# Odd images' residual add moved from GpSimd to accumulating DMAs in a binary-convolution block

## The chip, the cores and the metric

The program runs on one core of a Trainium2 chip. The metric is device time in microseconds of that core, as the median of several executions. A profile comes from one execution of its own; its time and its span stand in the table below.

## What is computed

The input `x` is 32 images of 128 channels and 32 x 32 pixels, float32. Each image is group-normalised (32 groups of four channels), goes through two binary convolutions, and is added back. The reference, cut to what matters:

```python
def _L0_conv_ref(x, w1, gamma1, beta1, mean1, var1, w2, gamma2, beta2, mean2, var2):
    out = _pad(x)                                    # one row below, one column left and right
    out = _conv(bsign(out), bsign(w1))               # 2 x 3 taps, signs of input and weights
    out = jax.nn.relu(_bn(out, gamma1, beta1, mean1, var1))
    out = _pad(out)
    out = _conv(bsign(out), bsign(w2))
    out = _bn(out, gamma2, beta2, mean2, var2) + x   # here x is the normalised image
    return jax.nn.relu(out)
...
x = x + _L0_conv_ref(_gn(x), ...)
```

The last sum is the one this change is about: `x` plus the block's output, 128 x 1024 float32 per image.

## The kernel before

Channels are the partitions. All 32 images stay in SBUF in the tile `xs` (one slot per image, 4 KB per partition), loaded at the start by SyncE. A step `t` of the program works on several images at once, and every engine has its own in-order program, written as a loop over `t`; semaphores tie the engines together.

For image `i`: VectorE takes its moments (`bn_stats`, L362, seven steps ahead) and, once per batch of four images, folds them into group sums (`fold`, L380 to L391). GpSimd turns these into per-image scalars (`scalars`, L639 to L647, and `bias`, L651). ScalarE writes the sign of the normalised image into `planes0` (`sign`, L287). VectorE forms differences of rows with `tensor_tensor` on two SBUF inputs (`differences`, L408): `differences(0, i)` for the first convolution, `differences(1, i)` for the second. TensorE runs a convolution as a shared part (3 matmuls, L730), ScalarE copies ("seeds") that result into the second half of the accumulator (L316), and TensorE adds the part of its own (6 matmuls, L748). The first four images and every fourth one up to image 24 take their first convolution plain, without differences and seed, in 12 matmuls (L708). ScalarE thresholds the first convolution's sum into `planes1` (`threshold`, L302). After the second convolution VectorE writes `u = sums * y_scale + x` (`residual`, L434), ScalarE applies `relu` to `u` in place (L330), and GpSimd adds `u` to `xs` in four quarters of 128 x 256 (`add_input`, L661). SyncE stores the image.

`u` has four slots, so `residual(i)` waits until image `i - 4` is added (`out_ready`, in `residual`). The last five images (27 to 31) are split: GpSimd adds the first half in two quarters, VectorE the second half (`finish`, L457); image 31 is added by VectorE alone.

The order of a step on each engine is written out by hand. At step `t` of the steady part:

- TensorE: shared(0, t), own(1, t-3), shared(1, t-2), own(0, t).
- ScalarE: threshold(t-1), seed(0, t), sign(t+1), seed(1, t-2), relu(t-4).
- VectorE: moments, differences(1, t-1), residual(t-3), moments, differences(0, t+1), with the fold's five small operations spread through every fourth step.
- GpSimd: at every fourth step all ten scalar operations of a batch in a row, then in every step the four quarters of image t-5.
- SyncE: all loads, then the stores in the order of the images.

Of the kernel before, what the change touches and what calls it, by code (L numbers as in the profile page):

```python
# [5 lines left out]
ALU = mybir.AluOpType  # L6
# [15 lines left out]
def bass_preact_binary_conv(nc, x, w, prm, out):  # L22
# [38 lines left out]
    with ExitStack() as ctx:  # L61
# [79 lines left out]
        tail_out = sem("tail_out")  # L141
        stored = sem("stored")
        passed = sem("passed")
# [9 lines left out]
        def folds(b):  # L153

            if isinstance(b, int) and b < len(LAST_CHAIN):
                return FOLD * LAST_CHAIN[b]
            return FOLD * (b + len(CHAINS) - len(LAST_CHAIN))

        def scals(b):

            if isinstance(b, int) and b < len(LAST_CHAIN):
                return SCAL * b + LAST_CHAIN[b] - b
            return SCAL * b + len(CHAINS) - len(LAST_CHAIN)
# [9 lines left out]
        def paired(l, i, j):  # L173

            if l == 0 and isinstance(i, int) and i >= B - BATCH:
                return i + 1 - (NB - 1)
            return i + 1 if l == 1 else (BATCH - 1) * ((i - j) // BATCH) + (j if j >= PLAIN else j + 1)

        def plain(l, i, j, t):

            return l == 0 and (j == PLAIN if t is None else i < BATCH or (j == PLAIN and i < B - BATCH))

        def pass_over(eng, l, semaphore, j):

            if j != PLAIN:
                eng.sem_inc(semaphore[l])

        def added(i):

            if isinstance(i, int) and i >= B - TAIL:  # L190
                return ADDS * (B - TAIL) + (i - (B - TAIL) + 1) * ADDS // HALVES
            return ADDS * (i + 1)

        def bank(l, i, j, t):

            return acc[0 if t is not None and i >= LATE else l][:, j % 2]
# [16 lines left out]
        def seq(lo, hi, step):  # L213

            for t in range(lo, hi):
                step(t, t % BATCH, t)

        def at(d, t, j, tt):
            return t + d, (j + d) % BATCH, tt

        def has(i, t):

            return t is None or 0 <= i < B

        def wait_apart(eng, semaphore, value):

            eng.wait_ge(semaphore, value)
            if not isinstance(value, int):
                eng.sem_inc(passed)
# [3 lines left out]
        def _(sp):  # L233
# [31 lines left out]
        def _(act):  # L265
# [11 lines left out]
            def sign(i, j, t):  # L277

                if not has(i, t):
                    return  # L280
                if t is not None and i < len(LAST_CHAIN) * BATCH:
                    act.wait_ge(scal_step, chain_scals(chain_of(i)) + 1)
                else:
                    act.wait_ge(scal_step, scals((i - j) // BATCH) + 1)
                if t is None or i >= SLOTS[0]:
                    act.wait_ge(conv_done[0], i - SLOTS[0] + 1)
                nc.scalar.activation(even_odd(planes[0][:, j]), by_parity(image(i)), ACT.Sign,  # L287
                                     bias=neg_mean[:, i:i + 1]).then_inc(planes_ready[0], 1)

            def threshold(i, j, t):  # L290

                if not has(i, t):
                    return
                q = j % 2
                act.wait_ge(conv_done[0], i + 1)
                if t is not None and i == 0:
                    act.wait_ge(threshold_ready, 1)
                    act.wait_ge(pads_ready, 2)
                if t is None or i >= 2:
# [5 lines left out]
            def seed(l, i, j, t):  # L305

                if not has(i, t):
                    return
                if plain(l, i, j, t):
                    pass_over(act, l, seeded, j)  # L310
                    return
                if l == 1 and t is not None and i in range(*SEEDS):
                    return
                sums = bank(l, i, j, t)
                act.wait_ge(shared_done[l], paired(l, i, j))
                nc.scalar.copy(sums[:, 1, :], sums[:, 0, :]).then_inc(seeded[l], 1)  # L316

            def relu(i, j, t):

                if not has(i, t):  # L320
                    return
                act.wait_ge(bias_ready, (i - j) // BATCH + 1)
                if t is not None and i == B - 1:
                    for h in range(HALVES):
                        act.wait_ge(tail_u, h + 1)
                        nc.scalar.activation(u[:, j, half(h)], u[:, j, half(h)], ACT.Relu, bias=z_bias[:, i:i + 1],
# [3 lines left out]
                nc.scalar.activation(u[:, j, :], u[:, j, :], ACT.Relu, bias=z_bias[:, i:i + 1],  # L330
                                     scale=rstd[:, i:i + 1]).then_inc(v_ready, 1)

            def step(*now):
                threshold(*at(-1, *now))
                seed(0, *at(0, *now))
                sign(*at(1, *now))
                if now[2] == 0:
                    sign_w2()
                seed(1, *at(-2, *now))
                relu(*at(-4, *now))  # L340

            seq(-1, END, step)

        @block.vector
        def _(dve):
# [6 lines left out]
            def moments(h, i, j, t):  # L352

                if not has(i, t):
                    return
                if t is not None and i == 0 and h == 0:
                    dve.wait_ge(x_half, 16)
                elif h == 0 or (t is not None and i == 0):
                    dve.wait_ge(x_loaded[j], 16 * ((i - j) // BATCH + 1))
                    if t is None or i >= BATCH:  # L360
                        dve.wait_ge(aggr_done, i - BATCH + 1)
                ins = nc.vector.bn_stats(bn6[:, j, h, :], image(i)[:, half(h)])  # L362
# [3 lines left out]
            def aggregate(i, j, t):  # L366

                if not has(i, t):
                    return
                wait_apart(dve, bn_done, i + 1)  # L370
                nc.vector.bn_aggr(stat[:, j:2 * BATCH:BATCH], bn6[:, j].rearrange("p a s -> p (a s)")).then_inc(aggr_done, 1)  # L371

            def fold(n, i, base, gstat_read, c0=0, c1=BATCH):
# [14 lines left out]
                else:  # L388
                    if not isinstance(gstat_read, int) or gstat_read > 0:
# [4 lines left out]
            def differences(l, i, j, t):  # L394

                if not has(i, t):
                    return
                if plain(l, i, j, t):
                    pass_over(dve, l, diffs_ready, j)
                    return  # L400
                q = j % DIFFS[l]
                dve.wait_ge(planes_ready[l], i + 1)
                if t is None or i >= DIFFS[l]:
                    dve.wait_ge(conv_done[l], i - DIFFS[l] + 1)
                flat = planes[l][:, j % SLOTS[l]].rearrange("p r c -> p (r c)")
# [4 lines left out]
            def residual(i, j, t):  # L410

                if not has(i, t):
                    return
                sums = bank(1, i, j, t)
                dve.wait_ge(conv_done[1], i + 1)
                dve.wait_ge(scal_step, scals((i - j) // BATCH) + SCAL)
                if t is None or i >= BATCH:

                    dve.wait_ge(out_ready, added(i - BATCH))
                    if t is not None and i - BATCH >= B - TAIL:  # L420
                        dve.wait_ge(tail_out, i - BATCH - (B - TAIL) + 1)
                if t is not None and i == B - 1:
                    for h in range(HALVES):
                        rows = slice(h * (HR // HALVES), (h + 1) * (HR // HALVES))
                        for e in range(2):
                            ins = nc.vector.scalar_tensor_tensor(
                                out=by_parity(u[:, j, :])[:, e, rows], in0=sums[:, e, :].rearrange("p (r c) -> p r c", c=W)[:, rows],
# [5 lines left out]
                for e in range(2):  # L433
                    ins = nc.vector.scalar_tensor_tensor(  # L434
                        out=by_parity(u[:, j, :])[:, e], in0=sums[:, e, :].rearrange("p (r c) -> p r c", c=W),
# [3 lines left out]
            def late_seed(i, j):  # L439

                sums = bank(1, i, j, i)
# [349 lines left out]
```

## Time and profile before

| | |
|---|---|
| median of 3 runs | 165.23 us (165.12 to 165.42) |
| the profiled execution's own time | 165.17 us |
| its span in the profile | 163.4 us |
| busy: TensorE matmul / VectorE / ScalarE / GpSimd | 141.8 / 146.6 / 133.1 / 135.8 us |
| GpSimd quarters of the add (L661) | 116, 98.6 us busy |
| granted TensorE clock | 0.985 of full speed over the span |

The span is what the profiler saw between the first and the last instruction; 1.77 us of the execution's own time lie outside it. Busy time includes the time in which an instruction has started and is held up by another engine, so that a busy share of nearly 1 on two engines can mean that each holds up the other. Times in the rows below are counted from the span's start.

### The profile page before, as it was taken

The page shows a single profiled execution, that of the slowest core. Times are in us where ns is not written, and L with a number is a line of the kernel's source. Part 1 is how long each engine was busy: PE and PEld are TensorE (multiplying, and loading weights), DVE is VectorE, ACT ScalarE, POOL GpSimd, SP SyncE. Part 2 cuts the span into 40 slices and gives each one's busy share as a digit, 9 for nine tenths or more (in the row PEclk, how much of TensorE's full clock was granted, in tenths as well). Part 3 has the DMA queues.
Part 4 walks back from the last instruction along what each step waited for, and adds up shares of the span by engine and source line. Part 5 has one row for each costly group of instructions (what it writes and reads, how often), then busy time and mean ns, then how long its engine had stood idle before and what let it go on. Part 6 is the DMA issues. An engine that isn't in the chain of part 4 may idle for free.

```text
span 163.4 us, 2363 instructions
## 1 busy us (share of the span) xinstructions
PE 141.8 (87%) x625; PEld 59.6 (36%) x625; DVE 146.6 (90%) x288; ACT 133.1 (81%) x150; POOL 135.8 (83%) x232
## 2 busy tenths in 40 slices
PE   7676999799999999998999899999999976999500
PEld 2223444244344434443444244433444332344100
DVE  3599999999999999999999999999997839986990
ACT  3347757899979998999799989999799995769730
POOL 1754524927999899998999899989999899999990
PEclk9999999999999999999999999999999999999985
DMA  5999999999995503333143303540333306333577
GB/s 154 354 414 403 410 395 398 365 388 400 400 411 228 217 19 130 128 128 128 77 169 142 128 0 129 207 180 6 128 130 128 128 0 251 138 128 128 198 292 281
DMA packets 10524, 34.49 MB, mean 211 GB/s; under 512 B 1296, under 2 KB 1296, under 8 KB 10512
## 3 DMA queue, kind: packets, MB, share of 16 engines
q1 hardware_dynamic: 10368, 34.35, 53.5%
q8 instruction: 5, 0.08, 0.2%
q14 instruction: 7, 0.06, 0.1%
q10 hardware_dynamic: 144, 0.00, 0.0%
HBM read 17.57 MB, written 16.78 MB: 210 GB/s over the span
## 4 chain that ended last, share of the span: by engine, by line
POOL 72%; DVE 12%; issue 5%; DMA 3%; PE 2%; ACT 1%; SPq 1%; POOLq 1%; DVEq 0%
POOL xs L661 58%; DVE bn L362 6%; POOL rstd L644 4%; DMA xs<-x 3%; DVE u L434 2%; POOL z_bias L651 2%; PE acc L708 2%; POOL neg_mean L639 2%; DVE diffs L408 1%; POOL gtmp L643 1%; POOL mean_shift L647 1%; POOL y_scale L646 1%; POOL gtmp L642 1%; POOL gtmp L640 1%; POOL gtmp L645 1%
## 5 line engine op out<-in xcount | busy, mean ns | idle before, releaser
L661 POOL TENSOR_TENSOR xs<-xs,u 128x256 f32<-128x256 f32 x116 | 98.6, 887 | 0.0
L748 PE MATMUL acc<-diffs,w_sign 128*128 128x512 bf16 x324 | 80.0, 383 | 4.7 <-DVE acc L443 2.5
L748 PEld LDWEIGHTS acc<-diffs,w_sign 128*128 128x128 bf16 x324 | 30.7, 97 | 47.0 <-DVE diffs L408 6.1
L408 DVE TENSOR_TENSOR diffs<-planes 128x1088 bf16<-128x1088 bf16 x54 | 44.1, 819 | 2.9 <-ACT planes L302 2.8
L730 PE MATMUL acc<-planes,w_sum 128*128 128x512 bf16 x162 | 44.5, 383 | 1.7 <-DVE u L434 1.7
L434 DVE SCALAR_TENSOR_TENSOR u<-acc,y_scale,xs 128x512 f32<-128x512 f32 x62 | 43.2, 737 | 2.9 <-POOL xs L661 2.8
L362 DVE BATCH_NORM_STATS2 bn<-xs 128x6 f32<-128x512 f32 x64 | 41.5, 673 | 3.1 <-DMA xs<-x 3.1
L302 ACT ACTIVATE planes<-acc,th_bias 128x1024 bf16<-128x1024 f32 x32 | 35.5, 1109 | 5.3 <-PE acc L748 3.5
L287 ACT ACTIVATE planes<-xs,neg_mean 128x1024 bf16<-128x1024 f32 x32 | 36.8, 1151 | 3.2 <-POOL neg_mean L599 2.4
L330 ACT ACTIVATE u<-u,z_bias,rstd 128x1024 f32<-128x1024 f32 x31 | 38.4, 1240 | 0.8 <-DVE u L434 0.8
L316 ACT COPY acc<-acc 128x512 f32<-128x512 f32 x50 | 29.4, 588 | 8.9 <-PE acc L730 8.9
L708 PE MATMUL acc<-planes,w_sign 128*128 128x512 bf16 x120 | 29.1, 383 | 4.0 <-ACT planes L287 4.0
L730 PEld LDWEIGHTS acc<-planes,w_sum 128*128 128x128 bf16 x162 | 15.4, 97 | 22.7 <-ACT planes L302 2.6
L708 PEld LDWEIGHTS acc<-planes,w_sign 128*128 128x128 bf16 x120 | 11.4, 97 | 19.1 <-ACT planes L287 2.5
L639 POOL TENSOR_TENSOR neg_mean<-gstat,neg_share 128x4 f32<-128x4 f32 (+1 forms) x8 | 3.0, 378 | 9.6 <-DVE gstat L391 9.6
L644 POOL TENSOR_TENSOR rstd<-gtmp,neg_half 128x4 f32<-128x4 f32 x8 | 8.2, 1027 | 0.7
L691 PE MATMUL acc<-warm 128*128 128x512 bf16 x16 | 5.4, 509 | 1.2 <-DVE warm L346 1.2
L371 DVE BATCH_NORM_AGGREGATE stat<-bn 128x2 f32<-128x12 f32 x32 | 6.2, 194 | 0.2
L457 DVE TENSOR_TENSOR xs<-xs,u 128x512 f32<-128x512 f32 x6 | 5.3, 900 | 1.0 <-ACT u L330 1.0
L383 DVE TENSOR_TENSOR stat<-stat,mean_sq 128x4 f32<-128x4 f32 (+2 forms) x11 | 4.4, 396 | 0.2
L651 POOL TENSOR_TENSOR z_bias<-mean_shift,z_shift 128x4 f32<-128x4 f32 x8 | 3.8, 478 | 0.6
L268 ACT ACTIVATE w_sign<-w_raw 128x768 bf16<-128x768 f32 x1 | 0.8, 842 | 4.1 <-DMA w_raw<-w 4.1
(59 smaller groups left out, 45.8 us busy)
## 6 DMA issues: line engine op xcount, KB each, us to landing
xs<-x SPq DMA_DIRECT2D x31, 512.0 KB, 5.3
out<-xs SPq DMA_DIRECT2D x27, 512.0 KB, 2.6
out<-xs SPq DMA_DIRECT2D x10, 256.0 KB, 2.3
w_raw<-w SPq DMA_DIRECT2D x2, 384.0 KB, 6.3
xs<-x SPq DMA_DIRECT2D x2, 256.0 KB, 2.9
prm_sb<-prm ACTq DMA_DIRECT2D x1, 4.0 KB, 2.9
```

Source lines behind the costliest of these rows:

```text
L287: nc.scalar.activation(even_odd(planes[0][:, j]), by_parity(image(i)), ACT.Sign, bias=neg_mean[:, i:i + 1]).then_inc(planes_ready[0], 1)
L302: nc.scalar.activation(even_odd(planes[1][:, q]), acc[0][:, q].rearrange("p e (r c) -> p e r c", c=W), ACT.Sign, bias=th_bias[:]).then_inc ...
L316: nc.scalar.copy(sums[:, 1, :], sums[:, 0, :]).then_inc(seeded[l], 1)
L330: nc.scalar.activation(u[:, j, :], u[:, j, :], ACT.Relu, bias=z_bias[:, i:i + 1], scale=rstd[:, i:i + 1]).then_inc(v_ready, 1)
L362: ins = nc.vector.bn_stats(bn6[:, j, h, :], image(i)[:, half(h)])
L408: nc.vector.tensor_tensor(diffs[l][:, q].rearrange("p e r c -> p e (r c)"), even, odd, ALU.subtract).then_inc(diffs_ready[l], 1)
L434: ins = nc.vector.scalar_tensor_tensor(out=by_parity(u[:, j, :])[:, e], in0=sums[:, e, :].rearrange("p (r c) -> p r c", c=W), scalar=y_sca ...
L644: done(nc.gpsimd.tensor_tensor(rstd[:, cols], var_eps, neg_half[:], ALU.pow))
L661: nc.gpsimd.tensor_tensor(xi, xi, u[:, j, half(h, ADDS)], ALU.add).then_inc(out_ready, 1)
L708: ins = nc.tensor.matmul(acc[0][:, j % 2, e, :], w_sign[:, 0, g * KW + k, :], row[:, :, k:k + W], start=(g + k == 0), stop=(g == 1 and k = ...
L730: ins = nc.tensor.matmul(sums[:, 0, :], w_sum[:, l, k, :], planes[l][:, j % SLOTS[l], EROWS:EROWS + HR, k:k + W], start=(k == 0), stop=(k ...
L748: ins = nc.tensor.matmul(sums[:, e, :], w_sign[:, l, e * KW + k, :], diffs[l][:, q, e, :, k:k + W], start=False, stop=(k == KW - 1), skip_ ...
```

## The change

The thirteen odd images below image 27 are no longer added by GpSimd's own instructions. GpSimd issues one DMA per such image that adds `u` onto `xs` in SBUF (`accum_op=ALU.add`), once `relu` has written `u`. VectorE's `residual` four images on and SyncE's store wait for that DMA's semaphore instead of `out_ready`.

Even images are still added by GpSimd, but two quarters in one step and two in the next. Each pair waits for `diffs_ready[1]`: until VectorE's `differences(1, t-1)`, the first difference of that step, is through. The nine scalars and the bias of a batch are spread over four steps.

The rest of the diff takes a second and third index argument out of the helpers. TensorE's and ScalarE's instructions and their order stay as they were, and so does VectorE's order.

```diff
+        def by_dma(i):
+
+            return i % 2 == 1 and i < B - TAIL
...
+        def wait_added(eng, i):
+
+            if by_dma(i):
+                eng.wait_ge(x_added[i % BATCH], 16 * (i // BATCH + 1))
+            else:
+                eng.wait_ge(out_ready, added(i))
...
             for i in range(B - TAIL):
-                sp.wait_ge(out_ready, added(i))
+                wait_added(sp, i)
                 sp.dma_start(out_dram[i], xs[:, i, :]).then_inc(stored, 16)
...
-                    dve.wait_ge(out_ready, added(i - BATCH))
...
+                    wait_added(dve, i - BATCH)
...
+            def add_by_dma(i):
+
+                if has(i) and by_dma(i):
+                    pool.wait_ge(v_ready, i + 1)
+                    pool.dma_start(image(i), u[:, i % BATCH, :], accum_op=ALU.add).then_inc(x_added[i % BATCH], 16)
+
+            def add_input(i, h0, h1, diffs_done):
+
+                if not 0 <= i < B - 1 or by_dma(i):
+                    return
+                tail = i >= B - TAIL
+                if tail:
+                    h1 = min(h1, ADDS // HALVES)
+                else:
+                    pool.wait_ge(diffs_ready[1], diffs_done)
+                if h0 == 0:
+                    pool.wait_ge(v_ready, i + 1)
...
-            def step(t, j, tt):
-                now = (t, j, tt)
+            for t in range(END + 1):
+                b = (t + 2) // BATCH
+                spread = 2 <= b < NB
                 if t == BATCH - 1:
...
-                elif j == 2 and BATCH < t and t + 2 < B:
-                    scalars(t + 2, (t + 2) // BATCH)
-                    bias(t + 2)
-                if tt is None or t - 5 < B - 1:
-                    add_input(*at(-5, *now))
...
+                if spread and t % BATCH == 2:
+                    scalars(b, 0, 1)
+                add_by_dma(t - 5)
+                if t % 2 == 0:
+                    add_input(t - 6, 2, ADDS, min(t, B))
+                add_input(t - 5, 0, 2, min(t, B))
+                if spread and t % BATCH == 3:
+                    scalars(b, 1, 4)
+                elif spread and t % BATCH == 0:
+                    scalars(b, 4, 6)
+                elif spread and t % BATCH == 1:
+                    scalars(b, 6, SCAL)
+                    bias(b)
```

GpSimd before, at the start of one cycle of four images in the steady part: the scalars of a batch, then the quarters of image 1 (the word behind each row names the semaphores it waits for; `v_ready` counts the finished `relu`s):

```order
L639 TENSOR_TENSOR neg_mean<-gstat,neg_share 128x4 [waits fold_step]
L640 TENSOR_SCALAR gtmp<-gstat 128x4 [waits scal_step]
L641 TENSOR_TENSOR gtmp<-neg_mean 128x4 [waits scal_step]
L642 TENSOR_TENSOR gtmp<-gtmp 128x4 [waits scal_step]
L643 TENSOR_SCALAR gtmp<-gtmp 128x4 [waits scal_step]
L644 TENSOR_TENSOR rstd<-gtmp,neg_half 128x4 [waits scal_step]
L645 TENSOR_TENSOR gtmp<-gtmp,rstd 128x4 [waits scal_step]
L646 TENSOR_TENSOR y_scale<-gtmp,half_scale 128x4 [waits scal_step]
L647 TENSOR_TENSOR mean_shift<-neg_mean,rstd 128x4 [waits scal_step]
L651 TENSOR_TENSOR z_bias<-mean_shift,z_shift 128x4 [waits scal_step]
L661 TENSOR_TENSOR xs<-xs,u 128x256 [waits v_ready]
L661 TENSOR_TENSOR xs<-xs,u 128x256 x3
```

GpSimd now, from the same kind of place on (the row that begins with `DMA` is the accumulating transfer):

```order
L610 TENSOR_TENSOR neg_mean<-gstat,neg_share 128x4 [waits fold_step]
L643 DMA xs<-u 128x1024 [waits v_ready,scal_step]
L658 TENSOR_TENSOR xs<-xs,u 128x256 [waits diffs_ready1]
L658 TENSOR_TENSOR xs<-xs,u 128x256
L658 TENSOR_TENSOR xs<-xs,u 128x256 [waits v_ready,diffs_ready1]
L658 TENSOR_TENSOR xs<-xs,u 128x256
L612 TENSOR_SCALAR gtmp<-gstat 128x4
L614 TENSOR_TENSOR gtmp<-neg_mean 128x4 [waits scal_step]
L616 TENSOR_TENSOR gtmp<-gtmp 128x4 [waits scal_step]
L643 DMA xs<-u 128x1024 [waits v_ready,scal_step]
L658 TENSOR_TENSOR xs<-xs,u 128x256 [waits diffs_ready1]
L658 TENSOR_TENSOR xs<-xs,u 128x256
```

Only `neg_mean`, which ScalarE's signs wait for, still stands at the head; in a cycle of four images there are eight quarters in four pairs and two DMAs where sixteen quarters stood.

VectorE before, at the residual of an odd image in the same part of the program (`out_ready` counts GpSimd's quarters):

```order
L371 BN_AGGR stat<-bn 128x2 [waits bn_done]
L408 TENSOR_TENSOR diffs<-planes 128x1088 [waits conv_done1,planes_ready1]
L434 SCALAR_TENSOR_TENSOR u<-acc,y_scale,xs 128x16x32 [waits out_ready,scal_step,conv_done1]
L434 SCALAR_TENSOR_TENSOR u<-acc,y_scale,xs 128x16x32
L362 BN_STATS bn<-xs 128x6
```

VectorE now, at the same place (`x_added3` is the semaphore of the DMAs of every fourth image):

```order
L352 BN_AGGR stat<-bn 128x2 [waits bn_done]
L388 TENSOR_TENSOR diffs<-planes 128x1088 [waits conv_done1,planes_ready1]
L414 SCALAR_TENSOR_TENSOR u<-acc,y_scale,xs 128x16x32 [waits x_added3,scal_step,conv_done1]
L414 SCALAR_TENSOR_TENSOR u<-acc,y_scale,xs 128x16x32
L343 BN_STATS bn<-xs 128x6
```

Nothing moved here; the wait is on the DMA's landing in place of GpSimd's fourth quarter.

## Rows read from the trace of the kernel before

**Rows 1.** The page's chain that ended last: shares of the span by engine.

```profile
POOL 72%; DVE 12%; issue 5%; DMA 3%; PE 2%; ACT 1%; SPq 1%; POOLq 1%; DVEq 0%
```

**Rows 2.** Busy time by stretch: PE, PEld, DVE, ACT, POOL; clock, DMA share, GB/s.

```profile
59.88:77.34 17.46, 16.86 (x76) 7.15 (x75) 17.39 (x33) 16.82 (x20) 16.73 (x28) 1.00 0.30 121
```

**Rows 3.** VectorE's groups in 59.88 to 77.34: shapes, count, busy us, mean ns.

```profile
L408 DVE TENSOR_TENSOR diffs<-planes 128x1088 bf16<-128x1088 bf16 x7 | 5.9, 843 | 0.0
L383 DVE TENSOR_TENSOR stat<-stat,mean_sq 128x4 f32<-128x4 f32 x1 | 0.7, 681 | 0.0
L380 DVE TENSOR_TENSOR mean_sq<-stat 128x4 f32<-128x4 f32 x1 | 0.5, 535 | 0.0
```

**Rows 4.** GpSimd's groups in 59.88 to 77.34.

```profile
L661 POOL TENSOR_TENSOR xs<-xs,u 128x256 f32<-128x256 f32 x17 | 13.7, 844 | 0.0
L651 POOL TENSOR_TENSOR z_bias<-mean_shift,z_shift 128x4 f32<-128x4 f32 x2 | 1.3, 666 | 0.2
L639 POOL TENSOR_TENSOR neg_mean<-gstat,neg_share 128x4 f32<-128x4 f32 x1 | 0.7, 681 | 0.0
```

**Rows 5.** VectorE in order of time: start, us, line, operation [idle before <-releaser].

```profile
33.77 0.16 DVE L380 TENSOR_TENSOR mean_sq<-stat 128x4 f32<-128x4 f32 x1
...
72.22 1.22 DVE L408 TENSOR_TENSOR diffs<-planes 128x1088 bf16<-128x1088 bf16 x1
...
75.28 0.70 DVE L408 TENSOR_TENSOR diffs<-planes 128x1088 bf16<-128x1088 bf16 x1
```

**Rows 6.** GpSimd in order of time, single instructions.

```profile
61.89 0.73 POOL L661 TENSOR_TENSOR xs<-xs,u 128x256 f32<-128x256 f32 x1
...
62.58 1.21 POOL L661 TENSOR_TENSOR xs<-xs,u 128x256 f32<-128x256 f32 x1
...
55.20 0.20 POOL L639 TENSOR_TENSOR neg_mean<-gstat,neg_share 128x4 f32<-128x4 f32 x1
```

**Rows 7.** TensorE in order of time: first matmuls of steps 8, 24, 25, 28, 30.

```profile
42.83 1.49 PE L708 MATMUL acc<-planes,w_sign 128*128 128x512 bf16 x6
...
112.29 1.49 PE L708 MATMUL acc<-planes,w_sign 128*128 128x512 bf16 x6
...
116.92 0.82 PE L730 MATMUL acc<-planes,w_sum 128*128 128x512 bf16 x3
...
128.92 0.82 PE L730 MATMUL acc<-planes,w_sum 128*128 128x512 bf16 x3
...
139.69 0.82 PE L730 MATMUL acc<-planes,w_sum 128*128 128x512 bf16 x3
```

**Rows 8.** ScalarE in order of time: thresholds, the relu of image 9, a late seed.

```profile
65.04 1.11 ACT L302 ACTIVATE planes<-acc,th_bias 128x1024 bf16<-128x1024 f32 x1
...
68.12 1.24 ACT L330 ACTIVATE u<-u,z_bias,rstd 128x1024 f32<-128x1024 f32 x1
69.27 1.10 ACT L302 ACTIVATE planes<-acc,th_bias 128x1024 bf16<-128x1024 f32 x1
...
77.71 1.11 ACT L302 ACTIVATE planes<-acc,th_bias 128x1024 bf16<-128x1024 f32 x1
...
80.88 0.57 ACT L316 COPY acc<-acc 128x512 f32<-128x512 f32 x1 [1.02 <-PE acc L730]
...
82.50 1.11 ACT L302 ACTIVATE planes<-acc,th_bias 128x1024 bf16<-128x1024 f32 x1
```

**Rows 9.** VectorE in order of time: the residuals of images 13 and 25.

```profile
80.59 1.40 DVE L434 SCALAR_TENSOR_TENSOR u<-acc,y_scale,xs 128x512 f32<-128x512 f32 x2
...
134.22 1.41 DVE L434 SCALAR_TENSOR_TENSOR u<-acc,y_scale,xs 128x512 f32<-128x512 f32 x2 [2.77 <-POOL xs L661]
```

**Rows 10.** The end: GpSimd's last quarter, VectorE's last add, SyncE's last two issues.

```profile
158.41 1.17 POOL L661 TENSOR_TENSOR xs<-xs,u 128x256 f32<-128x256 f32 x1
157.79 1.21 DVE L457 TENSOR_TENSOR xs<-xs,u 128x512 f32<-128x512 f32 x1
159.98 0.92 SPq L257 DMA_DIRECT2D out<-xs  x2
```

**Rows 11.** SyncE's store line L249: issue ns, then us from issue to landing.

```profile
L249 SPq DMA_DIRECT2D out<-xs x27: 332/332/432, 43.4 to 151.7; - x27
DMA to landing us min/median/max: 2.6/2.6/6.0
```

More of the change, by code:

```diff
@@ L211, in by_parity, with has @@
             return rows.rearrange("p (r e c) -> p e r c", e=2, c=W)
[L213 to L229, printed above, removed]
+        def has(i):
+            return 0 <= i < B
         END = B + 4
@@ L329, in relu @@
                 act.wait_ge(u_ready, i + 1)
-                nc.scalar.activation(u[:, j, :], u[:, j, :], ACT.Relu, bias=z_bias[:, i:i + 1],
+                nc.scalar.activation(u[:, i % BATCH, :], u[:, i % BATCH, :], ACT.Relu, bias=z_bias[:, i:i + 1],
                                      scale=rstd[:, i:i + 1]).then_inc(v_ready, 1)
[L333 to L337, printed above, removed]
+            for t in range(-1, END):
+                threshold(t - 1)
+                seed(0, t)
+                sign(t + 1)
+                if t == 0:
                     sign_w2()
-                seed(1, *at(-2, *now))
-                relu(*at(-4, *now))
-            seq(-1, END, step)
+                seed(1, t - 2)
+                relu(t - 4)
         @block.vector
@@ L543, in step @@
                     fold(2, *chain)
-                if tt == B + 2:
+                if t == B + 2:
                     finish(B - 3)
-                residual(*at(-3, *now))
-                if tt is not None and t - 2 in range(*SEEDS):
-                    late_seed(*at(-2, *now)[:2])
+                residual(t - 3)
+                if t - 2 in range(*SEEDS):
+                    late_seed(t - 2)
                 if folding:
@@ L551, in step @@
                 else:
-                    moments(1, *at(AHEAD, *now))
-                differences(0, *at(1, *now))
+                    moments(1, t + AHEAD)
+                differences(0, t + 1)
                 if folding:
                     fold(4, *chain)
-                    moments(1, *at(AHEAD, *now))
-                if tt is not None and B - TAIL <= t - 4 < B - 3:
+                    moments(1, t + AHEAD)
+                if B - TAIL <= t - 4 < B - 3:
                     finish(t - 4)
-                if tt == B + 3:
+                if t == B + 3:
                     finish(B - 1)
-            seq(0, END, step)
+            for t in range(END):
+                step(t)
         @block.gpsimd
@@ L663, in _ @@
-            scalars(0, 0, CHAINS[2][0])
+                    nc.gpsimd.tensor_tensor(xi, xi, u[:, i % BATCH, half(h, ADDS)], ALU.add).then_inc(out_ready, 1)
+            scalars(0, 0, SCAL, CHAINS[2][0])
             first_neg_mean(3)
```

290 lines of the change are left out of this document (137 added, 153 removed).

## The prediction

> **What bounds the kernel now.** I read the chain that ended last first: GpSimd holds 72% of the span [rows 1]. The steady part comes next, in stretches of one cycle (four images, 17.46 us). There GpSimd is busy for 16.73 us, and its ten small operations leave only the gaps between them; VectorE is busy for 17.39 us [rows 2]. Two engines without idle time at once look like two bounds, but a good part of both sums is one engine standing in the other's way. On VectorE a difference takes 0.70 us or less where it is undisturbed and 1.22 us where it is not [rows 5], and 0.843 us in the mean of the cycle [rows 3]; the fold's two small `tensor_tensor` take 0.535 and 0.681 us [rows 3] against 0.16 us early on [rows 5]. On GpSimd a quarter takes 0.73 or 1.21 us [rows 6], 0.844 us in the mean, and `neg_mean` 0.681 us [rows 4] against 0.20 [rows 6]. All of these instructions read two SBUF operands; moments and residuals, with one, never vary. So the trace shows each of the two engines starting an instruction and being held until the other's ends.
>
> Without that, VectorE would need 17.39 - 7 x (0.843 - 0.70) - (0.535 - 0.16) - (0.681 - 0.16) = 15.5 us per cycle. GpSimd, without the lost time of its quarters (16 x 0.114 = 1.8), of `neg_mean` and of the bias (0.5 each), would need about 13.9 us and its gaps. What would be late next is TensorE: step 24, a plain one of 21 matmuls, takes 116.92 - 112.29 = 4.63 us without a gap, 0.2205 us per matmul, so a cycle of 75 matmuls needs 16.54 us [rows 7]. ScalarE needs 4.23 us in a step (65.04 to 69.27); in the plain step 4.79 us less a wait of 1.02, so 3.77; per cycle 3 x 4.23 + 3.77 = 16.46 us [rows 8]. The kernel is therefore close to balanced, and the most that GpSimd can give back in a cycle is about 0.85 us.
>
> **The change, part by part.** *Thirteen images leave GpSimd.* 52 quarters at 0.844 us are 43.9 us of GpSimd's time [rows 4], 6.8 us per cycle. Left are eight quarters at 0.73 (5.8 us), the small operations (16.73 - 16 x 0.844 = 3.2 us) and some 0.7 us of gaps: 9.7 us and two DMA issues. GpSimd stops being a bound if an issue holds it for less than (16.65 - 9.7) / 2 = 3.5 us.
>
> *What an issue costs GpSimd.* No row shows it. From below, SyncE's issue of the same size takes 0.33 us [rows 11]; from above, GpSimd might be held until the transfer has landed, 2.6 to 6.0 us for a store of that size [rows 11]. I take 1 us, an estimate three times SyncE's row, as issuing only queues work and no engine here waits for its own store; both ends stay in the range.
>
> *What the transfer takes.* It reads `u` and the old `xs` and writes `xs`. The nearest rows are the stores of the same 512 KB: 2.6 us to landing in the median, 6.0 at worst [rows 11]. Half as much again or twice that gives 4 to 12 us, and I take 5.2, twice the median, because the DMA engines are busy for 0.30 of a steady cycle [rows 2]. What it may take: `relu` of image 9 ends at 68.12 + 1.24 = 69.36 [rows 8] and the residual of image 13, which needs that slot of `u`, starts at 80.59 [rows 9], so there are 11.2 us, about 10 once the cycle is shorter and the issue has had its turn. At 1 + 5.2 us it is hidden; the cover is three steps of the four-slot ring. By the Trainium skill, "DMA: Bandwidth & Descriptors", section "Anatomy of one DMA", a GpSimd-issued copy takes about 2.0 us plus its bytes over 436 GB/s; as an estimate that makes 3.2 us here, and by it alone the late transfer below would have next to no chance. No run has shown such a DMA here, so the rival keeps its chance.
>
> *The hold.* Each pair waits for the first difference of its step. Behind that difference VectorE has the residual (1.40 us [rows 9], one SBUF operand) and a `bn_stats` before the next difference; a pair of 2 x 0.73 us fits there. Queued behind a waiting pair on GpSimd are the scalars of that step and the next image's DMA; those who wait for it are the residual of the fourth image on and the store. The second pair begins one step after the first, some 4 us, and ends about a step before that residual: no cost. If the cover goes, a pair that reaches the second difference costs VectorE up to 1.22 - 0.70 = 0.5 us.
>
> *Spread scalars.* `neg_mean` stays at the head, so signs are no later. The rest comes up to three steps later and is needed by a residual two steps after that. A scalar may still hold a difference, up to 0.5 us per cycle; VectorE's new idle time, 16.65 - 15.5 = 1.1 us per cycle, covers it.
>
> *Order on TensorE, ScalarE, VectorE* is untouched, so nothing is added there.
>
> **The sum.** Between the starts of steps 8 and 24 a cycle takes (112.29 - 42.83) / 4 = 17.37 us [rows 7]. Steps 24 to 27 already show what TensorE does when VectorE is relieved (its moments end there): 128.92 - 112.29 = 16.63 us [rows 7]. Since VectorE keeps its moments in the cycles before, I take 16.75: 4 x 0.62 = 2.5 us. Steps 28 and 29 take 139.69 - 128.92 = 10.77 us for 36 matmuls, which need 7.94 [rows 7]; in them the backlog on GpSimd comes due, as the residual of image 25 waits 2.77 us for a quarter [rows 9]. Without the backlog I take 8.2: 2.6 us. At the end GpSimd's last quarter ends at 158.41 + 1.17 = 159.58, and three store issues follow, the last starting about 160.4 [rows 10]. Without the backlog VectorE's last add, 159.0 today and held up by those quarters, ends near 158.3 and is followed by one issue: up to 1.9 us, of which I take 1.5, because some adds of both engines still meet there. Together 6.6 us off the profiled execution's own 165.17 us: 158.6. That execution is 0.06 us below the median, so the two are treated as one.
>
> **Rivals.** *The plain step decides (A).* Every cycle ScalarE waits 1.02 us for TensorE in the plain step [rows 8]. If that wait stays, a cycle is three ScalarE steps and one TensorE step, 3 x 4.23 + 4.63 = 17.3 us, and only the backlog and the end are saved: 165.17 - 0.3 - 2.6 - 1.5 = 160.8. For it speaks that the wait is there in every cycle; against it that steps 24 to 27 ran at 16.63, and that ScalarE may fall a microsecond behind TensorE, which hides the wait.
>
> *Issues hold GpSimd for about 3 us (B).* Then GpSimd needs 9.7 + 6 = 15.7 us per cycle, pairs reach the second difference, and VectorE loses two times 0.5 us: 16.5 us for an in-order engine beside one at 16.54. I put such a cycle at 17.1, so 1.1 us saved there, and 0.5 us less at the end: 165.17 - 1.1 - 2.6 - 1.0 = 160.5. For it: differences do hold up GpSimd's instructions [rows 6]. The Trainium skill, "SBUF — State Buffer", section "SBUF: two separate sides", states a rule of that kind: descriptors issued by GpSimd cannot be written while VectorE runs in a two-port mode, and a DMA of 620 ns then takes 3100.
>
> *The transfer lands late (slower).* If issue and transfer together exceed some 10 us, each residual of an odd image is late by the excess, once per cycle of the ring. At 12 us plus 1, the excess is 3: cycles of 19.6 us, 5 x (19.6 - 17.4) = 11 us more, less the 4.1 of backlog and end: about 172. It turns slower than now when the excess passes 1.5 us, at about 11.5 us in all. For it stands the worst store row, 6.0 us, in the time of the loads; against it the DMA engines' 0.30 share later.
>
> *Nothing changes*: VectorE's 15.5 is wrong and it remains the bound. The same instruction at 0.70 and 1.22 us speaks against it.
>
> **How the numbers follow.** Forecast 0.60 (157.2 to 160.0), A 0.15, B 0.10, late transfer 0.11, nothing 0.04. The best case takes 16.54 in each cycle, 7.94 for the two steps and 1.9 at the end: 3.3 + 2.8 + 1.9 = 8.0, so 157.2; quieter early steps may give 0.4 more, 156.8. The upper end takes in A and B with a late start: 163. Outside are most of the late transfer, "nothing", and little else. Within 0.2% (0.33 us, about what can be measured here) I put 0.03; faster 0.86; slower 0.11.
>
> **What would show it.** Right: differences at 0.67 to 0.71 us throughout, quarters at 0.73, GpSimd idle for a third of a cycle, TensorE's cycle at 16.6 to 16.9 and its gaps gone, no wait of a residual for GpSimd near step 28, and a last store that follows VectorE. Wrong: a GpSimd DMA row of over 3 us (B), the 1.02 us wait before the seed still there (A), residuals of odd images waiting for a DMA (late transfer).

## The result, and the profile after

The changed kernel takes 159.93 us in the median of 4 runs (159.56 to 160.17), the kernel before 165.18 beside it: a ratio of 0.968 (0.966 to 0.971). The forecast was 158.6, its range 156.8 to 163.0. The profiled execution took 160.17 us with a span of 158.3. Here and below, a median and its range take in every execution, a ratio only those within 1.5% of the kernel's fastest, which matters for e3 and e6 alone.

Page of the changed kernel: engines, the chain that ended last, the groups that the prediction spoke of, the accumulating DMAs.

```profile
PE 141.0 (89%) x625; PEld 60.2 (38%) x625; DVE 136.9 (86%) x288; ACT 133.2 (84%) x150; POOL 96.4 (61%) x193
PE 44%; DVE 17%; DMA 16%; POOL 10%; issue 6%; ACT 3%; SPq 1%; POOLq 1%; DVEq 0%; ACTq 0%
L658 POOL TENSOR_TENSOR xs<-xs,u 128x256 f32<-128x256 f32 x64 | 48.7, 803 | 32.5 <-DVE diffs L388 26.9
L388 DVE TENSOR_TENSOR diffs<-planes 128x1088 bf16<-128x1088 bf16 x54 | 38.4, 712 | 7.0 <-ACT planes L286 7.0
L643 POOL DMA_DIRECT2D xs<-u x13 | 12.2, 938 | 4.4 <-POOL neg_mean L610 1.8
```

GpSimd held 72% of the chain before [rows 1]; now TensorE holds 44% and GpSimd 10%. A difference takes 0.712 us in the mean, close to its undisturbed 0.70 [rows 5]. GpSimd waits 26.9 us for differences: that is the hold.

Busy time of two cycles, columns as in [rows 2]:

```profile
60.02:76.89 16.87, 16.70 (x76) 7.22 (x75) 15.51 (x33) 16.44 (x20) 10.75 (x21) 1.00 0.82 232
93.52:110.14 16.62, 16.62 (x76) 7.23 (x75) 15.67 (x33) 16.43 (x20) 11.18 (x21) 1.00 0.66 192
```

TensorE in order of time, the first matmuls of steps 8, 24, 28 and 30, which answer to [rows 7]:

```profile
43.14 1.49 PE L712 MATMUL acc<-planes,w_sign 128*128 128x512 bf16 x6
...
110.14 1.49 PE L712 MATMUL acc<-planes,w_sign 128*128 128x512 bf16 x6
...
126.77 0.82 PE L733 MATMUL acc<-planes,w_sum 128*128 128x512 bf16 x3
...
134.93 0.83 PE L733 MATMUL acc<-planes,w_sum 128*128 128x512 bf16 x3
```

From these the 5.1 us between the spans come out, after minus before:

| stretch | before | after | difference |
|---|---|---|---|
| start to step 8 | 42.83 | 43.14 | +0.31 |
| steps 8 to 23, four cycles | 69.46 | 67.00 | -2.46 |
| steps 24 to 27 | 16.63 | 16.63 | 0.00 |
| steps 28 and 29 | 10.77 | 8.16 | -2.61 |
| step 30 to the end of the span | 23.71 | 23.37 | -0.34 |

VectorE is busy for 15.5 and 15.7 us of these two cycles, TensorE nearly throughout, and a late cycle takes 16.62 or 16.63. The first two took 16.88 and 16.87, since two DMAs landed late in the time of the loads: those of images 1 and 5, over 9 us after their issue. From 30 to 60 us the DMA engines are busy all the time (a share of 1.00, 345 GB/s); from 70 to 140 us the share is 0.67, and these DMAs land after 4.5 to 4.7 us. The issue for image 1 and the two residuals that waited (GpSimd and VectorE in order of time):

```profile
37.95 1.12 POOL L643 DMA_DIRECT2D xs<-u  x1 [0.33 <-POOL neg_mean L610]
...
47.56 1.41 DVE L414 SCALAR_TENSOR_TENSOR u<-acc,y_scale,xs 128x512 f32<-128x512 f32 x2 [1.30 <-DMA xs<-u]
...
64.43 1.41 DVE L414 SCALAR_TENSOR_TENSOR u<-acc,y_scale,xs 128x512 f32<-128x512 f32 x2 [1.29 <-DMA xs<-u]
```

The line of the accumulating DMA, issue to landing, over the whole run:

```profile
DMA to landing us min/median/max: 4.5/4.6/9.5
```

The end in order of time, which answers to [rows 10]: GpSimd waits 2.85 us for the last difference of all, at 144.50, and then has ten quarters in a row until 145.31 + 9.23 = 154.54.

```profile
144.50 0.73 DVE L388 TENSOR_TENSOR diffs<-planes 128x1088 bf16<-128x1088 bf16 x1 [0.32 <-ACT planes L286]
...
145.31 9.23 POOL L658 TENSOR_TENSOR xs<-xs,u 128x256 f32<-128x256 f32 x10 [2.85 <-DVE diffs L388]
...
151.73 2.23 DVE L437 TENSOR_TENSOR xs<-xs,u 128x512 f32<-128x512 f32 x2
```

### The profile page after: what moved, and what is told of

Same layout as the page of the kernel before. It is cut to its first block, busy times and chain, and to the rows that moved or that the text cites. A ratio compares the mean times of both kernels' runs of the same rounds, so it can differ in the third digit from the quotient of the medians.

```text
span 158.3 us, 2341 instructions
## 1 busy us (share of the span) xinstructions
PE 141.0 (89%) x625; PEld 60.2 (38%) x625; DVE 136.9 (86%) x288; ACT 133.2 (84%) x150; POOL 96.4 (61%) x193
## 4 chain that ended last, share of the span: by engine, by line
PE 44%; DVE 17%; DMA 16%; POOL 10%; issue 6%; ACT 3%; SPq 1%; POOLq 1%; DVEq 0%; ACTq 0%
PE acc L751 25%; PE acc L733 13%; DMA xs<-u 12%; POOL xs L658 7%; PE acc L712 7%; DVE bn L343 7%; DVE u L414 4%; DMA xs<-x 4%; DVE diffs L388 3%; ACT planes L286 1%; DVE stat L352 1%; ACT u L313 1%; ACT planes L271 1%; POOLq L61 1%; POOL rstd L620 1%
## 5 line engine op out<-in xcount | busy, mean ns | idle before, releaser
L658 POOL TENSOR_TENSOR xs<-xs,u 128x256 f32<-128x256 f32 x64 | 48.7, 803 | 32.5 <-DVE diffs L388 26.9
L388 DVE TENSOR_TENSOR diffs<-planes 128x1088 bf16<-128x1088 bf16 x54 | 38.4, 712 | 7.0 <-ACT planes L286 7.0
L733 PEld LDWEIGHTS acc<-planes,w_sum 128*128 128x128 bf16 x162 | 15.7, 98 | 21.0 <-issue 2.0
L643 POOL DMA_DIRECT2D xs<-u x13 | 12.2, 938 | 4.4 <-POOL neg_mean L610 1.8
L620 POOL TENSOR_TENSOR rstd<-gtmp,neg_half 128x4 f32<-128x4 f32 x8 | 9.3, 1158 | 0.7
L610 POOL TENSOR_TENSOR neg_mean<-gstat,neg_share 128x4 f32<-128x4 f32 (+1 forms) x8 | 1.6, 199 | 7.1 <-DVE gstat L372 7.1
L624 POOL TENSOR_TENSOR y_scale<-gtmp,half_scale 128x4 f32<-128x4 f32 x8 | 3.7, 462 | 0.6
```

What stands on the lines that cost most here:

```text
L388: nc.vector.tensor_tensor(diffs[l][:, q].rearrange("p e r c -> p e (r c)"), even, odd, ALU.subtract).then_inc(diffs_ready[l], 1)
L643: pool.dma_start(image(i), u[:, i % BATCH, :], accum_op=ALU.add).then_inc(x_added[i % BATCH], 16)
L658: nc.gpsimd.tensor_tensor(xi, xi, u[:, i % BATCH, half(h, ADDS)], ALU.add).then_inc(out_ready, 1)
L733: ins = nc.tensor.matmul(sums[:, 0, :], w_sum[:, l, k, :], planes[l][:, i % SLOTS[l], EROWS:EROWS + HR, k:k + W], start=(k == 0), stop=(k ...
```

## The experiments

Each ratio is against the kernel before on the same chip. Diffs are against the changed kernel.

### The end: e1_tail_free

```diff
-                else:
+                elif diffs_done < B:
                     pool.wait_ge(diffs_ready[1], diffs_done)
```

> Edit: the changed kernel, but the second pair of image 26 no longer waits for the last difference (every other hold stays). Theory 'held tail': in the changed kernel GpSimd waits from about 142.5 to 145.3 us for differences(1, 31) and then has ten quarters in a row, the last ending at 154.5 us; freed, that pair starts at about 142.5, GpSimd follows relu through images 27 to 30, its last quarter ends near 151.5 and VectorE's last add ends the kernel: 1.2 to 1.6 us less, 158.3 to 158.7 us. Rival 'the end is bound by TensorE and VectorE': no change, 159.6 to 160.2 us.

157.48 us (156.62 to 158.09), ratio 0.954 (0.950 to 0.958). The end of its GpSimd and VectorE in order of time:

```profile
140.99 7.01 POOL L658 TENSOR_TENSOR xs<-xs,u 128x256 f32<-128x256 f32 x8 [2.49 <-DVE diffs L388]
...
148.22 3.78 POOL L658 TENSOR_TENSOR xs<-xs,u 128x256 f32<-128x256 f32 x4 [0.22 <-ACT u L313]
...
153.09 0.69 DVE L437 TENSOR_TENSOR xs<-xs,u 128x512 f32<-128x512 f32 x1 [0.28 <-ACT u L309]
```

GpSimd is done at 152.00 and VectorE adds last, as the prediction had wanted of the change itself. Between the ratios lie 0.014 x 165.2 = 2.3 us, more than was expected. One wait on one pair had cost the whole end. This version beats both kernels.

### The hold: e2_no_hold

```diff
-                else:
-                    pool.wait_ge(diffs_ready[1], diffs_done)
```

> Edit: the changed kernel with no pair waiting for a difference at all. Theory 'the hold buys little': VectorE has about 1.1 us per cycle to spare beside TensorE, so blocked differences (mean back to 0.75 to 0.85 us) stay hidden and only the freed tail shows: 158.4 to 159.2 us, TensorE's cycle still 16.6 to 16.9 us. Rival 'the hold keeps TensorE fed': a cycle of 17.0 to 17.3 us, 160 to 161.5 us in spite of the freed tail.

165.48 us (164.70 to 166.16), ratio 1.002 (1.000 to 1.005): without the hold nothing is left of the gain. TensorE's cycle is 18.24 us, VectorE is busy for 18.17 of it. This row of VectorE is there once in every cycle (55.14, 73.38, 91.62, 109.86), with GpSimd around it:

```profile
91.01 0.94 POOL L643 DMA_DIRECT2D xs<-u  x1 [0.30 <-POOL neg_mean L610]
...
91.62 2.38 DVE L388 TENSOR_TENSOR diffs<-planes 128x1088 bf16<-128x1088 bf16 x1
91.69 3.57 POOL L656 TENSOR_TENSOR xs<-xs,u 128x256 f32<-128x256 f32 x4
```

The difference started first, by 0.07 us, while the issue was still running (to 91.95), and yet ended at 94.00, after two of the quarters. Before the change a difference that met GpSimd took 1.22 us [rows 5]. Both expectations are missed: the hold is worth 165.48 - 159.93 = 5.5 us. That is net of what it costs at the end, which e2 frees as well; against e1, which frees the end alone, its worth is 165.48 - 157.48 = 8.0 us.

### The DMAs alone: e3_dma_alone

```diff
-                if spread and t % BATCH == 2:
-                    scalars(b, 0, 1)
+                elif t % BATCH == 2 and 2 <= b < NB:
+                    scalars(b, 0, SCAL)
+                    bias(b)
                 add_by_dma(t - 5)
-                if t % 2 == 0:
-                    add_input(t - 6, 2, ADDS, min(t, B))
-                add_input(t - 5, 0, 2, min(t, B))
...
+                add_input(t - 5, 0, ADDS, 0)
```

(The hold is out, too.)

> Edit: only the first part of the change: odd images by DMA, even images in four quarters in one step as before, scalars in one block as before, no hold. Theory 'the relief of GpSimd is what counts': cycle of 16.6 to 17.0 us, total 158.5 to 160.2 us. Rival 'the hold and the spreading carry a good part': four quarters in a row meet two differences of VectorE and the block of scalars delays the transfers: cycle of 17.1 us or more, 161 to 163 us.

173.76 us (169.87 to 178.94); the ratio is 1.033 (1.026 to 1.040). GpSimd has 52 quarters less, and the kernel is slower than before. No theory had that. The profile is of the longest execution, so its sizes aren't carried to the others, but the event of e2 is in it, once in every cycle (63.49, 83.12, 102.76, 122.38), and larger: with four quarters in a row behind the issue the difference ends after all four.

```profile
63.22 0.94 POOL L643 DMA_DIRECT2D xs<-u  x1
...
63.49 4.07 DVE L388 TENSOR_TENSOR diffs<-planes 128x1088 bf16<-128x1088 bf16 x1
63.90 3.06 POOL L656 TENSOR_TENSOR xs<-xs,u 128x256 f32<-128x256 f32 x4
```

### The odd adds left out: e4_odd_left_out and e9_no_hold_odd_out

```diff
                     pool.wait_ge(v_ready, i + 1)
-                    pool.dma_start(image(i), u[:, i % BATCH, :], accum_op=ALU.add).then_inc(x_added[i % BATCH], 16)
+                    nc.gpsimd.memset(left_out[:], 0.0).then_inc(x_added[i % BATCH], 16)
```

> Edit: the changed kernel with the add of the thirteen odd images left out; GpSimd sets one small column and signals in the place of the transfer, so the output lacks these sums. Theory 'the transfers cost only their two late landings': residuals 7 and 9 no longer wait 1.3 us each, two cycles fall from 16.88 to 16.63, total 159.2 to 159.6 us. Rival 'the extra DMA traffic slows more than that' (loads, stores, end): 157.5 to 158.8 us.

159.18 us (158.56 to 159.76), ratio 0.9645 (0.961 to 0.968): all thirteen DMAs together cost about 0.004 x 165 = 0.6 us, near what the two late landings account for (twice 0.25; the first two cycles here take 16.63 and 16.62). The two intervals overlap, so the 0.6 is no firm size. (The expectation calls the first residual that waits 7; by the rows it is that of image 5.)

e9 is the same edit without the hold:

> The version without any hold (e2, 165.5 us, a cycle of 18.24) once more, with the adds of the thirteen odd images left out: in the place of each DMA GpSimd writes one number to a scratch tile. In e2 one difference per cycle took 2.38 us; it began beside a DMA issue and ended after two quarters. Theory 'the DMA issue ahead of the quarters lets two of them pass': without the DMA that difference takes 1.2 to 1.3 us like the others that meet a quarter, the cycle falls by about 1.1 us to 17.1, and the total to 160 to 161. Rival 'four quarters in a row without the hold do it, whatever is ahead of them': the 2.4 us row stays, cycle 18.2, total 164 to 165.5.

156.76 us (156.65 to 157.02), ratio 0.9505 (0.947 to 0.954), a cycle of 16.63: the 2.4 us row is gone and the time fell further than the theory asked. A difference that now meets a pair, behind the one-number write:

```profile
69.73 0.10 POOL L644 MEMSET left_out<- 128x1 f32 x1
69.78 2.01 POOL L657 TENSOR_TENSOR xs<-xs,u 128x256 f32<-128x256 f32 x2
...
70.53 0.67 DVE L389 TENSOR_TENSOR diffs<-planes 128x1088 bf16<-128x1088 bf16 x1
```

Here the difference goes between the two quarters (2.01 us for the pair instead of 1.41), and GpSimd, which has time, is the one that loses. Beside e4 this also shows what the hold is worth without any issue: the 0.014 between the two ratios is what e1 found for the end, and the cycle is 16.63 in both, so nothing is left for the steady part.

### Issue or transfer: e12_tiny_dma

Without the hold, and

```diff
-                    pool.dma_start(image(i), u[:, i % BATCH, :], accum_op=ALU.add).then_inc(x_added[i % BATCH], 16)
+                    pool.dma_start(image(i)[:, 0:1], u[:, i % BATCH, 0:1], accum_op=ALU.add).then_inc(x_added[i % BATCH], 16)
```

> e2 (no hold) once more, each accumulating DMA cut to the first of an image's 1024 columns (128 pieces of 4 bytes instead of 4096); the other columns of the odd images get no sum. The issue on GpSimd stays, in its place, and the transfer all but goes. With the whole DMA e2 took 165.5 us and a cycle of 18.24; with none (e9) 156.8 and 16.63. Theory 'the issue does it' (some 0.9 us of GpSimd right ahead of the quarters, which puts two of them ahead of a difference): the difference of 2.4 us is back once per cycle, cycle 17.8 to 18.3, 163 to 165.5 us. Rival 'the 512 KB do it' (the transfer into and out of SBUF, or a residual that waits for its landing): 157 to 159 us.

165.35 us (164.84 to 166.07), ratio 1.001 (0.998 to 1.004), cycles of 18.25 and 18.21 us, and the row is back:

```profile
72.62 0.94 POOL L643 DMA_DIRECT2D xs<-u  x1 [0.30 <-POOL neg_mean L610]
...
73.23 2.38 DVE L388 TENSOR_TENSOR diffs<-planes 128x1088 bf16<-128x1088 bf16 x1
73.31 3.58 POOL L656 TENSOR_TENSOR xs<-xs,u 128x256 f32<-128x256 f32 x4
```

So it is the issue on GpSimd, not the 512 KB. The four cells, as ratios:

| | DMAs | DMA cut to 4 bytes a partition | odd adds left out |
|---|---|---|---|
| hold | 0.968 | | 0.9645 |
| no hold | 1.002 | 1.001 | 0.9505 |

In the changed kernel the same issue stands beside a difference and does no harm, because the quarters behind it wait (VectorE and GpSimd in order of time):

```profile
87.53 0.94 POOL L643 DMA_DIRECT2D xs<-u  x1 [0.30 <-POOL neg_mean L610]
...
87.77 0.67 DVE L388 TENSOR_TENSOR diffs<-planes 128x1088 bf16<-128x1088 bf16 x1
...
88.53 1.41 POOL L658 TENSOR_TENSOR xs<-xs,u 128x256 f32<-128x256 f32 x2
```

Why a difference that started first loses to two quarters behind an issue, and to one elsewhere, stays open; so does whether the issue acts by itself or by putting the quarters 0.9 us later.

### The hold without the DMAs: e5_hold_alone

On top of e1:

```diff
-            return i % 2 == 1 and i < B - TAIL
+            return False
...
-                if t % 2 == 0:
-                    add_input(t - 6, 2, ADDS, min(t, B))
-                add_input(t - 5, 0, 2, min(t, B))
+                add_input(t - 5, 0, ADDS, min(t, B))
```

> Built on the version without the hold of image 26's second pair (e1). No accumulating DMA: GpSimd adds the odd images too, so every image has its four quarters in one step, right after that step's first difference; scalars stay spread. GpSimd then needs 16 quarters x 0.73 = 11.7 us and some 3.2 us of small operations a cycle, 14.9 of 16.6. Theory 'the hold does the work': the first difference of each step is free, the second meets the end of the four quarters and loses up to 0.5 us; cycle 17.0 to 17.4 and 161 to 164 us, so that it is faster than before without any DMA. Rival 'the hold is worth nothing unless two thirds of GpSimd's work is gone': GpSimd waits for the difference, falls behind, and the residuals wait for it; over 165 us.

168.29 us (167.67 to 168.44), ratio 1.017 (1.010 to 1.023). The first two cycles after step 8 were 17.02 and 16.96 us, as the theory had it; then 18.54 and 17.39. The rival had the total, and half of the reason: GpSimd falls behind, and others wait for scalars that are queued behind its quarters. But from 60 to 131 us it never waits for a difference, as the rival had thought; it simply has too much to do, and is busy for 17.66 of the 18.54 us. Two of the waits for its scalars, later on:

```profile
130.53 1.41 DVE L414 SCALAR_TENSOR_TENSOR u<-acc,y_scale,xs 128x512 f32<-128x512 f32 x2 [1.39 <-POOL mean_shift L626]
130.67 0.20 POOL L610 TENSOR_TENSOR neg_mean<-gstat,neg_share 128x4 f32<-128x4 f32 x1
130.90 1.15 ACT L271 ACTIVATE planes<-xs,neg_mean 128x1024 bf16<-128x1024 f32 x1 [2.04 <-POOL neg_mean L610]
```

### The scalars: e6_no_spread and e10_block_behind

e6, on top of e1 (the three spread calls are out):

```diff
                 if spread and t % BATCH == 2:
-                    scalars(b, 0, 1)
+                    scalars(b, 0, SCAL)
+                    bias(b)
                 add_by_dma(t - 5)
```

> Built on e1. The scalars of a batch stand in one block again (nine and the bias in a row in every fourth step, ahead of that step's DMA and pairs); DMA and hold stay. Theory 'spread is cover only': the block delays that step's pairs by some 2 us, past the gap behind the first difference, and some small operations meet differences; 0.5 to 1.5 us slower than e1, 158 to 159 us. Rival 'VectorE has idle time enough': no change, 157 to 158.

167.15 us (165.69 to 169.74), ratio 1.009 (1.005 to 1.012): some 9 us slower than e1, and both theories missed. The profile is of an execution of 169.29 us, among the longest, so its sizes aren't carried to the others; the order of events is plain in it. All ten scalars run from 37.55 to 42.22; only then come that step's DMA and the second pair of the image before:

```profile
42.27 1.12 POOL L643 DMA_DIRECT2D xs<-u  x1
...
43.15 3.05 POOL L658 TENSOR_TENSOR xs<-xs,u 128x256 f32<-128x256 f32 x4
...
44.97 1.41 DVE L414 SCALAR_TENSOR_TENSOR u<-acc,y_scale,xs 128x512 f32<-128x512 f32 x2 [1.78 <-POOL xs L658]
...
51.93 1.41 DVE L414 SCALAR_TENSOR_TENSOR u<-acc,y_scale,xs 128x512 f32<-128x512 f32 x2 [3.66 <-DMA xs<-u]
```

One residual waits for the pair, the next odd one for the DMA. Later the block brings back the event of e2 in spite of the hold, in three cycles of four (63.63, 98.61, 116.15): issue and pair now come so late that they meet the first difference of the next step, and the pair waits only for that of its own.

```profile
63.35 0.94 POOL L643 DMA_DIRECT2D xs<-u  x1
...
63.63 2.72 DVE L388 TENSOR_TENSOR diffs<-planes 128x1088 bf16<-128x1088 bf16 x1
64.04 1.71 POOL L658 TENSOR_TENSOR xs<-xs,u 128x256 f32<-128x256 f32 x2
```

e10 keeps the block but moves it behind the two, `neg_mean` apart:

```diff
                 add_input(t - 5, 0, 2, min(t, B))
-                if spread and t % BATCH == 3:
-                    scalars(b, 1, 4)
-                elif spread and t % BATCH == 0:
-                    scalars(b, 4, 6)
-                elif spread and t % BATCH == 1:
-                    scalars(b, 6, SCAL)
+                if spread and t % BATCH == 2:
+                    scalars(b, 1, SCAL)
                     bias(b)
```

> Built on e1. neg_mean stays at the head of every fourth step, but the other eight scalars and the bias follow in a row behind that step's DMA and second pair instead of being spread over the next three steps. In e6 all ten stood ahead of them: the second pair ran 6 us later, the next residual waited 1.4 to 1.8 us for it, one waited 3.7 us for a DMA, 167.15 us. Theory 'what is queued behind the block costs, not the block': now nothing with a due time stands behind it, 157 to 158.5 us, as e1. Rival 'ten small operations in a row meet VectorE's and cost by themselves': 159 to 163.

157.75 us (157.08 to 158.88), ratio 0.958 (0.954 to 0.962), cycles of 16.62 and 16.63. Its interval meets e1's. So what counted was what stood behind the block, not that it was a block.

### Cover and landing: e7_two_loads and e11_dma_later

Both on top of e1.

```diff
-                sp.wait_ge(x_loaded[i % BATCH], 16 * (i // BATCH))
+                n = i - 2 if i >= 12 else i - BATCH
+                sp.wait_ge(x_loaded[n % BATCH], 16 * (n // BATCH + 1))
```

> Built on e1. From image 12 on only two loads of x are in flight instead of four. The accumulating DMAs of images 1 and 5, which landed 9 us after their issue in the time of the loads, then share the DMA engines with fewer packets. Theory 'queued behind loads': their landing falls to 5 to 6 us, the residuals of images 5 and 9 no longer wait 1.3 us for them, 0.3 to 0.5 us faster than e1 (about 157.0). Rival 'the late landing has nothing to do with the loads', or the loads come later: no change, or slower by a wait for x.

157.57 us (157.10 to 158.50), ratio 0.954 (0.949 to 0.958): no change. The landings didn't fall (median 6.3 us, longest 10.6), and residuals waited 1.2 us for them in sum. e1's own profile had only 0.7 us of such waits, so there was little to win; how much of the long early landings is the loads' doing isn't shown.

```diff
-                add_by_dma(t - 5)
+                add_by_dma(t - 6)
```

> Built on e1. Each accumulating DMA is issued one step (about 4.1 us) later. In e1 the DMA issued at 87.39 lands 4.6 us later, 92.0, and the residual that needs it starts at 96.41: 4.4 us to spare. Theory of the prediction (cover of about 10 us, each residual late by the excess): the steady cycles keep 16.6 us with next to nothing to spare, but the two DMAs that land 9 us after their issue among the loads are late by about 4 us each; 161 to 165 us in all. Rival 'there is more cover than that': 157 to 158.5, no residual waits for a DMA. Rival 'every cycle is late': over 168.

160.83 us (160.59 to 161.75), ratio 0.976 (0.972 to 0.980). The prediction's theory held in kind, and the time is just under its range: one residual waits for a DMA for 3.97 us, where two were expected, the cycle from 43.24 to 63.93 takes 20.69 us instead of 16.63, and later ones 16.62 again. The DMA of image 5 landed after 6.0 us here and nobody waited for it. VectorE in order of time:

```profile
50.33 1.41 DVE L414 SCALAR_TENSOR_TENSOR u<-acc,y_scale,xs 128x512 f32<-128x512 f32 x2 [3.97 <-DMA xs<-u]
```

### The bound: e8_two_taps

```diff
-                for k in range(KW):
+                taps = KW - l
+                for k in range(taps):
```

> Built on e1. Of the three taps that the shared part of the second convolution sums, the last is left out (one 128 x 512 matmul per image, 32 in all, 32 x 0.2205 = 7 us of TensorE), so the second convolution lacks it. Theory 'TensorE alone sets the cycle now': the cycle falls from 16.63 towards 75 - 4 = 71 matmuls, 15.7 us, and the total by 5 to 7 us. Rival 'close to balanced' (my prediction: ScalarE needs 16.46 us a cycle, 0.1 less than TensorE): the cycle falls by 0.1 to 0.3 us at most and the total by 0.5 to 2 us.

156.33 us (155.95 to 156.97), ratio 0.946 (0.941 to 0.951), beside 157.57 for e7 on the same chip. With four matmuls less, a late cycle falls from 16.63 to 16.41 us and ScalarE has no gap in it (fourth busy column):

```profile
93.36:109.77 16.41, 15.98 (x73) 6.77 (x72) 15.56 (x33) 16.41 (x20) 11.18 (x21) 1.00 0.69 203
```

TensorE alone would have given 71 x 0.2205 = 15.7. So TensorE and ScalarE are balanced to 0.2 us a cycle.

## Why the prediction was right, and where not

**The cycle.** Right on what bounds it; that the number fits to the hundredth is luck. Taken 16.75 us, measured 67.00 / 4 = 16.75 over steps 8 to 23, by another mix. The 0.12 us above 16.63 were taken for VectorE's moments, yet the two late cycles have their moments and take 16.63 and 16.62; the first two took 0.25 us more for late DMAs. VectorE's 15.5 us, worked out from the differences' 0.70, is what the windows show (15.51, 15.51 and 15.67 in three of the four cycles; 16.56 in the other, whose stretch holds one residual instruction more). e8 bears out ScalarE's 16.46 as the next bound (16.41).

**Steps 28 and 29.** Right: 8.16 for 8.2.

**The end.** Here the sum failed: 1.5 us were taken, 0.34 came. The step behind it is the one on the hold, "no cost". It looked at the steady part, where the second pair has a step to spare, and not at the last difference, after which no step follows: image 26's pair waited for it with all the split images' quarters behind. e1 takes that wait away and gets 2.3 us. In the profiled execution the sum is off by 160.17 - 158.6 = 1.6 us: 1.2 from here, 0.3 from a later start (VectorE waits 3.6 us for the first loads, before 3.1), and 0.1 that lies outside the span.

**The hold and the spread, in the steady part.** What each costs was right (next to nothing); what each is worth was not seen, so the gain came out right for a reason that was only part of the true one. The prediction let the gain follow from 52 quarters that leave GpSimd, and the rest come along. A pair that meets a difference was priced at up to 0.5 us; behind an issue it cost 1.7 us in e2. e3 shows that those quarters gone, by themselves, make the kernel slower; the change without the hold (e2) is no faster than the kernel before, and without the spread (e6) or without the DMAs (e5) even e1 is slower than it. The hold keeps quarters away from a difference right behind a DMA issue. The spread keeps that DMA and the second pair early, ahead of the residuals that wait for them and of the next step's difference; e10 shows that a block behind them does as well. The gain is the three together.

**The issue.** Taken 1 us, measured 0.94. Rival B, about 3 us, is refuted: no issue of the changed kernel took over 1.12 us, with differences running beside it (the rows at 87.53 and 87.77). The rule that the prediction quoted from the Trainium skill ("SBUF — State Buffer", section "SBUF: two separate sides") has a DMA issued by GpSimd wait while VectorE runs in a two-port mode; no run here shows such a wait. What e2 and e12 show is a loss in the other direction: VectorE is held, 1.7 us longer than undisturbed, when an issue has quarters right behind it. No bound of the prediction held that.

**The transfer.** Taken 5.2 us, measured 4.6 in the median and 9.5 at worst; cover about 10. The estimate went by a DMA share of 0.30, but the first three of these DMAs run at a share of 1.00. The late transfer stayed at two waits of 1.3 us. e11 takes a step of the cover away, and the rival appears with the price it was given, the excess (3.97 us of wait, 4.06 of cycle), but for one landing and not in every cycle.

**Rival A.** Refuted by the cycle of 16.63. ScalarE's wait in the plain step is still in the trace, but it has shrunk from 1.02 us to 0.18 before the seed at 97.02: ScalarE has 16.4 us of work in that cycle and little time left to wait.

## What to carry to other kernels

When a change has several parts, ask of each not only what it costs but what the others cost without it: here nothing of the gain was left when any one of the three was taken out, though it can be had with the scalars in one block elsewhere (e10). When work is held until another engine's event, look at the last event of the program, behind which nothing hides. And in an in-order queue, what stands behind a block of small operations decides its price: the same block cost some 9 us ahead of a DMA and a pair, and nothing that could be measured behind them.

## What the runs showed of the hardware

An accumulating DMA of 128 x 1024 float32 within SBUF holds GpSimd for 0.94 us and lands 4.6 us after its issue in the median, 9.5 at worst, where the DMA engines' share is 1.00. Cut to 4 bytes a partition (e12) the issue still takes 0.94 us, and the landing is at

```profile
DMA to landing us min/median/max: 2.0/2.1/6.5
```

So 4.6 - 2.1 = 2.5 us are the data's. The fixed part agrees with the 2.0 us of the Trainium skill ("DMA: Bandwidth & Descriptors", section "Anatomy of one DMA"); its 436 GB/s would make, as an estimate, 1.2 us of the rest, half of what these rows show for a DMA that accumulates.

A difference on VectorE that started 0.07 us ahead of a GpSimd quarter took 2.38 us when a DMA issue stood right ahead of that quarter, and at most 1.24 us in the other meetings of e2 and e12 between 60 and 125 us. In the profiles of e6 and e3 it took 2.72 us with two quarters behind the issue and 4.07 with four; with the quarters held (the changed kernel at 87.77) 0.67.
